# Second attention of a four-part layer as one pipeline over its sequences

**Trace summary.** The page is one execution under the profiler, slowest core; times in us unless marked ns, Lnnn a source line. Parts: engine busy times, 40 slices in busy tenths (PEclk is TensorE's granted clock), DMA queues, the critical chain, the costliest instruction groups (busy, mean ns, idle before and its releaser), DMA issues. The chain is left out here.

```text
span 934.1 us, 14206 instructions
## 1 busy us (share of the span) xinstructions
PE 746.4 (80%) x4471; PEld 636.9 (68%) x4471; DVE 542.1 (58%) x1259; ACT 387.4 (41%) x1058; POOL 412.7 (44%) x342
## 2 busy tenths in 40 slices
PE   5316899999996406999999980499939889999996
PEld 4215788888885404888888870367727678988885
DVE  6985786776764652333333335778865757734344
ACT  6813555555553342333333331388826211122210
POOL 0023653443442286258952006645433237754542
PEclk9757999999999557999999995699969999999999
DMA  8032000000000911669871003000002276333411
GB/s 305 12 104 68 1 1 2 1 1 1 1 1 18 381 57 47 221 235 339 277 270 35 24 19 113 12 1 0 1 15 89 68 173 160 95 99 119 111 31 46
DMA packets 38305, 83.00 MB, mean 89 GB/s; under 512 B 6400, under 2 KB 19072, under 8 KB 38176
## 3 DMA queue, kind: packets, MB, share of 16 engines
q1 hardware_dynamic: 25216, 57.76, 19.4%
q0 software_dynamic: 5856, 17.96, 5.6%
q10 hardware_dynamic: 7168, 6.43, 2.2%
HBM read 75.84 MB, written 9.31 MB: 91 GB/s over the span
## 5 line engine op out<-in xcount | busy, mean ns | idle before, releaser
L85 POOL TENSOR_TENSOR e_h_lo<-e_hid,e_h_hi 128x512 fp32r<-128x512 f32 x48 | 67.7, 1410 | 89.2 <-DVE e_h_hi L2019 89.2
L1807 ACT ACTIVATE e_silu<-e_ring 128x512 f32<-128x512 f32 x48 | 28.7, 598 | 139.7 <-PE e_ring L94 139.7
L1947 DVE TENSOR_TENSOR e_gated<-e_ring,e_silu 128x512 f32<-128x512 f32 x48 | 33.2, 691 | 86.0 <-PE e_ring L94 86.0
L680 POOL TENSOR_TENSOR probs_n<-probs,rinv 128x512 f32<-128x512 f32 x32 | 33.3, 1040 | 109.7 <-DVE rinv L752 109.7
L92 PE MATMUL e_ring<-e_yT_hi,e_w_hi 128*128 128x512 f32 x192 | 75.7, 394 | 5.6 <-DVE e_gated L1947 3.4
L898 POOL TENSOR_TENSOR c_w_lo<-c_w_lo,c_w_hi 128x1024 fp32r<-128x1024 f32 (+2 forms) x36 | 74.9, 2113 | 2.4 <-DMA c_w_hi<-in_pack 2.3
L92 PE MATMUL gu_ps<-c_w_hi,xT_hi 128*128 x184 | 73.9, 401 | 2.5 <-POOL c_w_lo L898 1.2
L93 PE MATMUL e_ring<-e_yT_lo,e_w_hi 128*128 128x512 f32 x192 | 75.1, 391 | 0.0
L94 PE MATMUL e_ring<-e_yT_hi,e_w_lo 128*128 128x512 f32 x192 | 74.8, 389 | 0.0
L1241 DVE TENSOR_TENSOR hid<-gu_ps,silu 128x256 f32<-128x256 f32 x92 | 35.8, 389 | 61.3 <-ACT silu L967 61.3
L94 PE MATMUL gu_ps<-c_w_hi,xT_lo 128*128 x184 | 67.9, 369 | 0.0
(11 more groups left out here) (316 smaller groups left out, 2325.8 us busy)
## 6 DMA issues: line engine op xcount, KB each, us to landing
c_w_lo<-in_pack SPq DMA_DIRECT2D x32, 512.0 KB, 6.6
c_w_hi<-in_pack POOLq DMA_DIRECT2D x20, 512.0 KB, 6.8
pack<-in_pack SPq DMA_DIRECT2D x24, 384.0 KB, 3.4
e_share<-c_rows SPq DMA_DIRECT2D x16, 384.0 KB, 5.0
e_share<-c_rows SPq DMA_DIRECT2D x16, 256.0 KB, 5.0
c_w_lo<-in_pack SPq DMA_DIRECT2D x8, 384.0 KB, 9.6
x_slots<-in_zeros SPq DMA_DIRECT2D x1, 2944.0 KB, 11.8
y_slots<-ys ACTq DMA_DIRECT2D x23, 128.0 KB, 2.4
```

Source lines behind the costliest of these rows:

```text
L85: return eng.tensor_tensor(out, x, high.bitcast(fp32), ALU.subtract)
L680: pool.tensor_tensor(pn[g % 2][:, :, :], probs[g % 2][:, :, :], rinv[:, G0 * g:G0 * (g + 1)].unsqueeze(2).to_broadcast([P, G0, P]), ALU.mu ...
L1947: dve.tensor_tensor(gated[n % EARLY_HALVES][:, :], bank(n, 1)[:, :], silu[n % 2][:, :], ALU.mult).then_inc(gated_done, 1)
```

**Timings so far.**

| what | before |
|---|---|
| median of three runs | 932.37 us |
| profiled execution, its own time | 936.19 us |
| its span in the profile | 934.1 us |
| TensorE busy | 746.4 us (80%) |
| VectorE busy | 542.1 us (58%) |
| ScalarE busy | 387.4 us (41%) |
| GpSimd busy | 412.7 us (44%) |

**Task.**

```python
def _dyn_quant(x):
    s = jnp.maximum(jnp.max(jnp.abs(x), axis=-1, keepdims=True) / 127.0, EPS)
    q = jnp.clip(jnp.round(x / s), -127.0, 127.0)
    return (q, s)

def _w8a8_linear(x, w, b):
    qx, sx = _dyn_quant(x)
    qw, sw = _quant_weight(w)
    y = jnp.einsum('bnc,oc->bno', qx, qw) * (sx * sw[:, 0])
    return y + b

# H = 16 heads of D = 16 channels
q = _w8a8_linear(x, wq, bq).reshape(B, N, H, D).transpose(0, 2, 1, 3)
k = (cond @ wk.T + bk).reshape(B, L, H, D).transpose(0, 2, 1, 3)
v = (cond @ wv.T + bv).reshape(B, L, H, D).transpose(0, 2, 1, 3)
scores = jnp.einsum('bhnd,bhld->bhnl', q, k) * inv_sqrt_d + mask[:, None]
attn = jax.nn.softmax(scores, axis=-1)
o = jnp.einsum('bhnl,bhld->bhnd', attn, v)
o = o.transpose(0, 2, 1, 3).reshape(B, N, C)
return _w8a8_linear(o, wo, bo)
...
x = x + _L1_xattn_ref(_layernorm(x, axis=-1), ctx_2048, mask_BxSxS2_ff0, ...)
```

**Modification.** The stage becomes one sequence of slots, four to a sequence, that every engine goes through in its own program order. In a slot a sequence's head group is scored, masked and exponentiated, while the rows of the sequence two ahead are gathered, normalised and rounded, and those of one or two behind are rounded again and projected. Scores are eight products of 32 partitions of queries with two masked heads' keys (256 columns), in four row groups of the array; the scale lies in the mask of the keys. Adding the mask and taking the maximum is one instruction per head, and one negation follows per group. A value product has 17 columns: 16 of the head and a column of ones that gives the row sum, so exponentials make no sums. The copies of the transposed probabilities, shared by VectorE and ScalarE before, are all on ScalarE. Rounded rows are transposed as fp32, with the rounding constant subtracted in the copy. The loop instruction goes, and all is unrolled.

```diff
+        def heads_of(g):
+            i = GROUPS - 1 - g
+            return (PAIR * i, PAIR * i + 1, H1 // 2 + PAIR * i, H1 // 2 + PAIR * i + 1)
+        def slots(step):
+            for n in range(-2 * GROUPS, (B + 2) * GROUPS + 3):
+                step(n, n // GROUPS, n % GROUPS)
...
             @block.scalar
+                def exps(b, g):
+                    act.wait_ge(max_done, GROUPS * b + g + 1)
+                    wait_past(act, pT_made, GROUPS * (b - 2) + g + 1)
                     for h in range(HG):
-                        t = act.activation(probs[g][:, h, :], sm[g][:, h, :], ACT.Exp, bias=negmax[:, par, n:n + 1],
-                                           accum_out=rsum[:, par, n:n + 1])
+                        t = act.activation(probs[b % 2][:, g, h, :], sm[b % 2][:, g, h, :], ACT.Exp, bias=negmax[:, b % 2, g, h:h + 1])
...
+                def step(n, b, g):
+                    if has(b):
+                        exps(b, g)
+                    if g == 0 and has(b + 1):
+                        q_scale(b + 1)
+                    if g == 1 and has(b - 2):
+                        yqT_copy(b - 2, 1)
+                    if g == 2 and has(b + 1):
+                        qT_copy(b + 1)
+                    if g == 3 and has(b + 2):
+                        yqT_copy(b + 2, 0)
+                    lagging(pT_copy, n - 2)
...
             @block.tensor
+                def scores(b):
+                    pe.wait_ge(qT_out, b + 1)
+                    pe.wait_ge(kz_done, b + 1)
+                    wait_past(pe, sm_done, GROUPS * b)
+                    wait_past(pe, r_scaled, b - 2)
+                    for c in range(CB):
+                        for g in range(GROUPS):
+                            i = GROUPS - 1 - g
+                            rows = slice(ROWS * i, ROWS * (i + 1))
+                            t = pe.matmul(s_bank[g][:, PAIR * P * c:PAIR * P * (c + 1)], qT[b % 2][rows, c, :],
+                                          kz[b % 2][rows, c, :, :].rearrange("p h s -> p (h s)"), start=(c == 0), stop=(c == CB - 1),
+                                          skip_group_check=True)
+                            if c == CB - 1:
+                                t.then_inc(s_made, 1)
...
+                def mix(n, b, g):
...
+                    pe.wait_ge(pT_out, n + 1)
+                    for i, h in enumerate(heads_of(g)):
+                        t = pe.matmul(o_bank[:, h, :], pT[g][:, i, :], vs[b % 2][:, h, :], start=(g == 0 and i == 0),
+                                      stop=(g == GROUPS - 1 and i == HG - 1), skip_group_check=True)
+                    t.then_inc(mixed, 1)
...
+                def step(n, b, g):
+                    if g == 0 and has(b):
+                        scores(b)
+                    lagging(turn_p, n - 2)
+                    if g == 0 and has(b + 1):
+                        project(b + 1, 0)
+                    if g == 1:
+                        if has(b + 1):
+                            turn_q(b + 1)
+                        if has(b - 2):
+                            turn_y(b - 2, 1)
+                    if g == 2 and has(b - 2):
+                        project(b - 2, 1)
+                    if g == 3 and has(b + 2):
+                        turn_y(b + 2, 0)
+                    lagging(mix, n - 3)
...
             @block.gpsimd
+                for b in range(B):
+                    if has(b + 2):
+                        spread(b + 2)
+                        keys(b + 2)
+                        add_bias(b + 2)
+                    if has(b + 1):
+                        values(b + 1)
+                    if has(b + 4):
+                        fetch(b + 4)
+                    if has(b - 2):
+                        add_rows(b - 2)
...
             @block.vector
+                def normal(b):
+                    dve.wait_ge(rstd_done, b + 1)
+                    dve.tensor_scalar(y[:, b, :], k.x1[:, b, :], mv[:, b, 0:1], rstd[:, b:b + 1], ALU.subtract, ALU.mult).then_inc(y_made, 1)
+                    dve.wait_ge(y_made, b + 1)
+                def widest(b, which):
+                    then(dve.tensor_reduce(top[:, which, b:b + 1], y[:, b, :], AX.X, ALU.max, apply_absolute_value=True))
+                    then(dve.tensor_scalar(step_x[:, which, b:b + 1], top[:, which, b:b + 1], 1.0 / QMAX, QEPS, ALU.mult, ALU.max))
+                    then(dve.reciprocal(inv_x[:, which, b:b + 1], step_x[:, which, b:b + 1]))
+                def round_rows(b, which):
+                    then(dve.tensor_scalar(y[:, b, :], y[:, b, :], inv_x[:, which, b:b + 1], MAGIC, ALU.mult, ALU.add))
+                    dve.tensor_scalar(y[:, b, :], y[:, b, :], MAGIC + QMAX, MAGIC - QMAX, ALU.min, ALU.max).then_inc(yq_done[which], 1)
+                def masked(b, g):
+                    dve.wait_ge(s_made, GROUPS * b + g + 1)
+                    wait_past(dve, exp_done, GROUPS * (b - 2) + g + 1)
+                    for h in range(HG):
+                        t = dve.tensor_tensor_reduce(sm[b % 2][:, g, h, :], s_bank[g][:, P * h:P * (h + 1)], mask[:, b, :], 1.0, NEG,
+                                                     ALU.add, ALU.max, high[:, b % 2, g, h:h + 1])
+                    t.then_inc(sm_done, 1)
+                    dve.wait_ge(sm_done, GROUPS * b + g + 1)
+                    dve.tensor_scalar(negmax[:, b % 2, g, :], high[:, b % 2, g, :], -1.0, None, ALU.mult).then_inc(max_done, 1)
+                def normalise(b):
+                    dve.wait_ge(mixed, GROUPS * (b + 1))
+                    then(dve.reciprocal(rinv[:, b % 2, :], o_bank[:, :, HD1]))
+                    dve.tensor_tensor(y[:, b, :].rearrange("p (h d) -> p h d", d=HD1), o_bank[:, :, 0:HD1],
+                                      rinv[:, b % 2, :].unsqueeze(2).to_broadcast([P, H1, HD1]), ALU.mult).then_inc(o_out, 1)
...
+                def step(n, b, g):
+                    if has(b):
...
+                        masked(b, g)
+                    if g == 0:
+                        if has(b - 2):
+                            round_rows(b - 2, 1)
+                        if has(b + 2):
+                            combine(b + 2)
+                    if g == 1 and has(b + 2):
+                        normal(b + 2)
+                        widest(b + 2, 0)
+                    if g == 2:
+                        if has(b + 2):
+                            round_rows(b + 2, 0)
+                        if has(b - 3):
+                            moments(b - 3)
+                    if g == 3:
+                        if has(b - 1):
+                            normalise(b - 1)
+                            widest(b - 1, 1)
+                        if has(b - 2):
+                            scale_rows(b - 2)
...
-        head_mask=(np.arange(P)[:, None] // HD1 == np.arange(HPB)[None]).astype(np.float32),
+        pair_mask=(np.arange(P)[:, None] // HD1 % PAIR == np.arange(PAIR)[None]).astype(np.float32) * np.float32(HD1 ** -0.5),
```

More of the change, by code:

```diff
@@ L1263 @@
 GROUPS = H1 // HG
-HPB = P // HD1
-STRIDE = P + HD1
+PAIR = 2
+ROWS = P // GROUPS
+WITH_SUM = HD1 + 1
 def cross_stage(nc, k, io):
@@ L1274, in cross_stage @@
         top, step_x, inv_x = m.sb("d_top", [P, 2, B]), m.sb("d_step", [P, 2, B]), m.sb("d_inv", [P, 2, B])
-        yq = m.sb("d_yq", [P, B, C], bf16)
-        yqT = m.sb("d_yqT", [P, CB, T], bf16)
+        unmagic = m.sb("d_unmagic", [P, 1])
+        yqT = [m.sb(f"d_yqT{i}", [P, CB, P], bf16) for i in range(2)]
         bias_row, bias_col = m.sb("bias_row", [P, C]), m.sb("bias_col", [P, CB])
-        identb = m.sb("d_identb", [P, P], bf16)
-        head_mask = m.sb("head_mask", [P, HPB])
+        pair_mask = m.sb("pair_mask", [P, PAIR])
@@ L1280, in cross_stage @@
         mask = m.sb("d_mask", [P, B, P])
[L1281 to L1288, removed]
+        qT = [m.sb(f"d_qT{i}", [P, CB, P]) for i in range(2)]
@@ L1289, in cross_stage @@
+        kz = [m.sb(f"kz{i}", [P, CB, PAIR, P]) for i in range(2)]
+        vs = [m.sb(f"vs{i}", [P, H1, WITH_SUM]) for i in range(2)]
+        sm = [m.sb(f"sm{i}", [P, GROUPS, HG, P]) for i in range(2)]
+        probs = [m.sb(f"d_probs{i}", [P, GROUPS, HG, P]) for i in range(2)]
+        pT = [m.sb(f"d_pT{i}", [P, HG, P]) for i in range(GROUPS)]
+        high, negmax = m.sb("d_high", [P, 2, GROUPS, HG]), m.sb("d_negmax", [P, 2, GROUPS, HG])
+        rinv = m.sb("d_rinv", [P, 2, H1])
         warm = m.sb("d_warm", [P, 1])
@@ L1290, in cross_stage @@
         banks = [m.ps(f"d_bank{i}", [P, 512]) for i in range(8)]
-        half = lambda i: banks[i][:, :].bitcast(bf16)
+        s_bank = [banks[i] for i in (7, 6, 1, 0)]
+        p_bank, o_bank = banks[2:4], banks[4][:, 0:H1 * WITH_SUM].rearrange("p (h d) -> p h d", h=H1)
+        row_bank = (banks[5], banks[7])
+        turned_at = [b[:, 0:C].rearrange("p (c s) -> p c s", c=CB) for b in row_bank]
+        made_at = [b[:, C:2 * C] for b in row_bank]
+        qT_at = banks[5][:, 0:C].rearrange("p (c s) -> p c s", c=CB)
```

(215 more changed lines are left out.)

125 lines of the change are left out of this document (28 added, 97 removed).

**Effect.** Run time went up by 0.54%.

The changed kernel takes 938.06 us (median of ten runs, 934.29 to 939.13) where the kernel before takes 932.69 us (ten runs): a ratio of 1.0054, with a 95% interval of 1.0037 to 1.0072. It is slower by half a per cent.

A forecast was written before the change was run, and what follows sets the result against it. TensorE bounds the attention loop before, VectorE carries the new one. Of 34 us saved (24 at the start, 10 at the end) 25 are given back in the loop and 9 stay: 924 us, range 910 to 940.

The forecast's parts named there:

- TensorE's shorter work: Attention loop: narrow value products and row-tiled scores gain nothing by themselves, as TensorE stops being the limit.
- VectorE, at about 13.5 us a sequence: Attention loop: VectorE carries everything in its program order, fused instructions, row work and waits, about 13.5 us a sequence.
- The half clock: Attention loop: TensorE, less busy, falls to clock 0.50, 13 to 16 us more, about 938 us; slower overall had 0.30.
- waits of 1.3 us a sequence: Attention loop, VectorE: 1.3 us a sequence added for waits and for GpSimd working throughout beside the normalising step.
- The start of the stage: Before the loop: first scores need only sequence 0's rows and start near 580 us, 24 us earlier.
- VectorE's own price: Attention loop: fused mask and maximum plus negation about 1.3 us a group, 5.2 us a sequence, with row work beside it.
- The normalising step: VectorE row work: 1.145 us on average before where GpSimd worked beside it, and GpSimd now works throughout.
- The stretch from first to last maximum: Attention loop: 94 us where it was about 69 us, so 25 us are given back.
- The end of the stage: After the last maximum: only sequence 7's projection is left, about 11 us for about 21 us, 10 us saved.
- The later stages: After the attention stage: taken as unchanged.

**Why the prediction was wrong.**

The prediction was 924 us in a range of 910 to 940, faster at 0.60. The kernel took 938.06 us, inside the range, on the other side of 932.69 us.

**The main cause: TensorE fell to half its clock in the new loop and became the limit again.** The step of the prediction that failed is that TensorE's shorter work would stop being the limit, gain nothing by itself, and leave VectorE, at about 13.5 us a sequence, to set the pace. Measured, VectorE has 11.2 us of work a sequence, and two sequences' scores lie 14.2 to 14.5 us apart in most of the loop. For two sequences, 626 to 655 us, TensorE is busy 28.80 of 28.80 us at a granted clock of 0.50. With nothing changed but the value products, widened from 17 to 136 columns and as many of them, the stage's clock went from 0.61 to 0.79, TensorE's busy time in it from 102.12 to 84.30 us, and the kernel to 923.25 us, 15 us less. No TensorE work was taken away there: at full clock eight instructions of these products took 1.09 us wide and 1.07 us narrow, so what shortened them is the clock. With each sequence's scores put ahead of the transposes and value products of the one before, and VectorE's row scaling moved to suit, 17 us of VectorE's waits for scores went, yet the kernel still took 934.87 us, and sequences at clock 0.50 took 14.2 us each with TensorE busy all the time. The half clock had stood in the prediction as one way to the other side, at about 938 us, and was taken for the less likely case.

**Behind it: scores and VectorE's work take turns.** The prediction counted waits of 1.3 us a sequence. In the changed kernel scores of the next sequence are queued behind the last transposes and value products, and one of their banks is free only when VectorE has scaled an older sequence's rows. VectorE waited 24.2 us for scores in the stage, about 3 us a sequence. In the two sequences from 597 to 626 us, at a mean clock of 0.74, TensorE too is idle for 2.5 us of each, so there, as far as the trace shows, this taking of turns sets the pace of 14.2 to 14.5 us. Where the clock is down throughout, it hides behind TensorE: the earlier scores alone gave 3 us (938.06 to 934.87 us). With the value products widened as well they gave 12 us, 923.25 to 911.30 us.

**The start of the stage: right.** It was said that scores would begin some 24 us earlier, about 17.6 us after the stage's start. They begin 17.8 us after it (552.75 to 570.50 us; 41.3 us before the change), and the first maximum comes 23.2 us earlier.

**VectorE's own price: near, a little high.** Mask, maximum and negation were put at 1.3 us a group. The third sequence's first group runs from 599.52 to 600.66 us, 1.14 us, and the mean of all 32 groups is 1.25 us; row work fills the rest of the sequence's 11.2 us. The normalising step was expected to stay near the 1.145 us that it took before, and took 0.675 us on average. The stretch from first to last maximum was put at 94 us and is 99.4 us; that the size is near is luck, as it wasn't VectorE's work that filled it.

**The end of the stage: half right.** About 11 us were forecast from the last maximum, 10 us less than before. They are 16.7 us, only 5.4 us less. The chain through transposes, products and projection runs on TensorE at 0.51 of its full clock there (676 to 686 us), and VectorE waits 5.2 us for the last value products alone.

**The later stages: wrong, by a smaller term.** They were taken as unchanged. The last stage, whose code is the same, took 241.2 us in the trace after and 237.1 us in the trace before. TensorE's busy time in it is 3.8 us longer, and the granted clock was lower in two places. Here are two stretches of the trace before, the second and the fifth of the stage, then those at the same distance from its start in the trace after (bounds and length in us; busy PE, PEld, DVE, ACT and POOL with the number of instructions; granted clock; DMA share and GB/s):

```profile
707.00:717.00 10.00, 9.99 (x60) 8.52 (x59) 3.47 (x17) 7.02 (x9) 3.65 (x2) 1.00 0.42 120
...
737.00:757.00 20.00, 16.59 (x77) 13.19 (x76) 12.42 (x21) 4.88 (x9) 1.97 (x1) 1.00 0.21 56
```

```profile
701.30:711.30 10.00, 10.00 (x56) 8.45 (x54) 2.25 (x7) 5.75 (x7) 3.63 (x2) 0.89 0.38 118
...
731.30:751.30 20.00, 16.59 (x71) 13.18 (x70) 12.97 (x24) 4.79 (x8) 1.97 (x1) 0.91 0.13 42
```

The four other kernels with the changed order show 239.9 to 242.8 us for this stage; the kernel before with nothing but narrow value products shows 237.1 us. Why the clock there goes with the order of the stage ahead was not tried.

So 23.2 us were gained at the start and 5.4 at the end, 31.9 were lost in between: the stage is 3.3 us longer, and the last stage 4.1 us. The medians, over more runs than the two traces, differ by 5.4 us. Against the forecast the stretch between the maxima is 5.4 us longer, the end 5.7 us and the last stage 4.1 us, which is about the 14 us between 924 and 938.06 us. That the figure of about 938 us, given in the prediction for the half clock, was met so closely is luck too: it put 13 to 16 us more into the loop alone.

**What stays open.** Why the clock fell isn't shown. Narrow products alone, in the kernel before with its full scores, left the clock of the loop at 1.00 and the time at 930.19 us, no difference. So narrowness is not enough; the row-tiled scores, the gaps of the new order, or both belong to it. With full scores (128 rows and 512 columns, not row-tiled) put back into the changed kernel the stage's clock rose to 0.73 but scores grew to 5.24 us and more in seven of eight sequences, and the kernel took 947.54 us, so the two could not be told apart.

**What to carry to other kernels.**

When a change makes TensorE's work shorter and takes it off the limit, price that work at half clock too, and ask whether it becomes the limit again: here 14.2 us a sequence at half clock stood against 11.2 us of VectorE. A product with the columns of zeros left out is no cheaper when it isn't the columns that set its pace, and it can cost the clock (0.61 in this stage, 0.79 with the columns put back). When a pipeline shows two limits of the same size, removing them one at a time may give less (3 us for the order, 15 us for the clock) than both together (27 us).

**What the hardware showed that was not expected.**

- TensorE stayed at half clock with no gap in its busy time: 14.15 of 14.20 us at 0.50 in the kernel with the scores put earlier, in four of five sequences in a row. The Trainium skill, TensorE: Matmul & The Clock Gate, section "Part 1: The HAM clock gate", says that the gated clock is the default and that activity releases it. By that the unbroken busy time here would have been expected to release it, if the profile's busy time is the activity meant; in these sequences it did not, and the measurement decides. A full row of busy time stands beside 0.50 here and beside 1.00 in the loop of the kernel before (20.00 of 20.00 us), so the clock column has to be read with it.
- Eight instructions of value products (the profile shows each product as two) took 1.06 us with 128 columns (before), 1.07 us with 17 columns and 1.09 us with 136, all at full clock; at half clock 1.73 to 1.89 us with 17 columns. Leaving zeros out saved nothing.
- Sixteen row-tiled score instructions took 2.09 us at half clock and 1.15 us at full; eight full ones, for the same scores, 5.24 to 6.60 us in seven of eight sequences, at a clock that changes (0.73 over the stage).
- The negation of four maxima takes 0.17 to 0.22 us in 28 of 32 groups, and 1.03 to 1.06 us in the four where GpSimd's masking of the keys starts with it or just ahead, as here:

```profile
603.74 1.06 DVE L1566 TENSOR_SCALAR d_negmax<-d_high 128x4 f32<-128x4 f32 x1
603.74 1.03 POOL L1482 TENSOR_TENSOR kz<-keys,pair_mask 128x512 f32<-128x512 f32 x1
```

Both start together, and VectorE ends with GpSimd. The Trainium skill, Trainium Architecture — The Big Picture, section "What this means for kernel authors", says that the port which VectorE and GpSimd share is locked as a whole and not divided; this pair of rows agrees.
